# Second attention: half rotation by transfers, products at steps 3, 5, 8 and 10, output halves in the next turn

### What does this kernel compute?

```python
def rotate_half(x):
    x1 = x[..., ::2]
    x2 = x[..., 1::2]
    return jnp.stack((-x2, x1), axis=-1).reshape(x.shape)

def apply_rope(t):
    ...
    return t * cos + rotate_half(t) * sin

h = rms_norm(x, norm_weight)
q, k, v = jnp.split(h @ w_qkv.T, 3, axis=-1)
...
q = apply_rope(q)
k = apply_rope(k)
...
k = jnp.concatenate([pm, k], axis=2)
v = jnp.concatenate([pm, v], axis=2)
scores = jnp.einsum('bhid,bhjd->bhij', q, k) * scale
scores = jnp.where(causal, scores, jnp.finfo(scores.dtype).min)
attn = jax.nn.softmax(scores, axis=-1)
out = jnp.einsum('bhij,bhjd->bhid', attn, v)
return out.transpose(0, 2, 1, 3).reshape(b, n, heads * dim_head) @ w_out.T
```

### Which lines change?

Before, VectorE multiplies a projection in `sa` by the cosine into `t1`, and exchanges neighbouring rows with a stream shuffle from `sa` into `sh`; the sine product of the query is GpSimd's, that of the key VectorE's. After, ScalarE copies the projection from `sa` into `t1` at steps 1 (query) and 3 (key), which frees the buffer; two transfers for each exchange even and odd rows from `t1` into `sh`; VectorE forms the cosine products in place at steps 3 and 10, the sine products at 5 and 8, and both sums at step 13. Both output halves are divided (steps 0 and 2) and projected (steps 1 and 5) in the next turn. Two of the copies that split the rotated query and key change places. Matmuls are the same in number and size. The semaphore for `sa` counts VectorE's releases alone, so that ring has a second counter (`sav`).

```diff
-    SUMS_AT, NORM_AT, OUT_AT = 7, (9, 1), (11, 3)
-    STACKS_AT = {0: [(0, 0)], 1: [(0, 1)], 2: [(1, 1), (0, 2)], 3: [(1, 0)], 4: [(1, 2)], 5: [(0, 3)], 6: [(1, 3)]}
+    SUMS_AT, NORM_AT, OUT_AT = 7, (0, 2), (1, 5)
+    STACKS_AT = {0: [(0, 0)], 1: [(0, 1)], 2: [(0, 2), (1, 1)], 3: [(1, 0)], 4: [(1, 2)], 5: [(0, 3)], 6: [(1, 3)]}
     STACK_NO = {piece: k + 1 for k, piece in enumerate(x for m in sorted(STACKS_AT) for x in STACKS_AT[m])}
-    SIN_AT, ROPE_AT = 6, (7, 13)
+    RAW_AT = {1: 0, 3: 1}
+    COS_AT, SIN_AT, ROPE_AT = {3: 0, 10: 1}, {5: 0, 8: 1}, 13
+    RECIP_AT = 0
     SA_USES = 2 * (1 + 2 + 2 * len(USES) + 2)
+    SAV_USES = SA_USES - 4
     ST_USES = 2 * (2 * NB + 2 + 2)
...
         sa_full, sa_free, st_full, st_free = sem("sa_full"), sem("sa_free"), sem("st_full"), sem("st_free")
-        sin_done, rope_done, stack_done, ql_done, kl_done = sem("sin_done"), sem("rope_done"), sem("stack_done"), sem("ql_done"), sem("kl_done")
+        rope_done, stack_done, ql_done, kl_done = sem("rope_done"), sem("stack_done"), sem("ql_done"), sem("kl_done")
         m_done, pv_done, add_done = sem("m_done"), sem("pv_done"), sem("add_done")
         vpm_done = sem("vpm_done")
-        sin_k_done = sem("sin_k_done")
+        raw_done, cos_done, sin_done = sem("raw_done"), sem("cos_done"), [sem("sin_done0"), sem("sin_done1")]
+        swap_done = [sem("swap_done0"), sem("swap_done1")]
...
+            def swapped(n, t):
+                sp.wait_ge(raw_done, n * 2 + t + 1)
+                for a in range(2):
+                    sp.dma_start(sh[t][a::2, :], t1[t][1 - a::2, :]).then_inc(swap_done[t], 16)
             def body(n, p, before, ahead):
                     return
+                if ahead is not None:
+                    for t in range(2):
+                        swapped(ahead, t)
                 for m in range(NB):
...
                 load_w(p, p)
+            for t in range(2):
+                swapped(0, t)
             pairs(sp, body, (st,))
...
         def _(pe):
-            sar, str_ = Ring(TURNS - 1, SA_USES), Ring(TURNS - 1, ST_USES)
-            def sa_use():
-                use, r = sar.next()
-                wait_if(pe, sa_free, use - 1)
+            sar, sav, str_ = Ring(TURNS - 1, SA_USES), Ring(TURNS - 1, SAV_USES), Ring(TURNS - 1, ST_USES)
...
+            freed = [(sa_free, 0), (sa_free, 0)]
+            def sa_use(raw=None):
+                _, r = sar.next()
+                wait_if(pe, *freed[-2])
+                freed.append((sa_free, sav.next()[0] + 1) if raw is None else (raw_done, raw))
                 return sa[r]
...
                 pe.wait_ge(w_ready[p], n // 2 * 32 + 32)
-                s = sa_use()
+                s = sa_use(n * 2 + t + 1)
                 for c in range(2):
...
             def body(n, p, before, ahead):
+                if before is not None:
+                    freed[:] = [(sa_free, sav.count() - 1), (sa_free, sav.count())]
                 uses = {}
...
                         proj_qk(ahead, 1 - p, QK_AT[m])
-                    if past is not None and m == OUT_AT[1]:
-                        proj_out(past, 1)
+                    if past is not None and m in OUT_AT:
+                        proj_out(past, OUT_AT.index(m))
                     if before is not None and m == SUMS_AT:
                         sums(before, 0)
-                    if before is not None and m == OUT_AT[0]:
-                        proj_out(before, 0)
                     if n is not None and m == TURN_AT[0]:
...
                 if n is None:
-                    proj_out(before, 1)
+                    for c in range(2):
+                        proj_out(before, c)
...
             proj_v(0, 0, lambda: None)
-            pairs(pe, body, (sar, str_))
+            pairs(pe, body, (sar, sav, str_))
...
         def _(act):
-            st = Ring(TURNS - 1, ST_USES)
+            st, sar = Ring(TURNS - 1, ST_USES), Ring(TURNS - 1, SA_USES)
...
                 if j == 0:
-                    wait_if(act, oT_done, n * 2 + c - 1)
                     out = esum[c][:, h, :]
...
+            def raw(n, t, use, r):
+                act.wait_ge(sa_full, use + 1)
+                wait_if(act, rope_done, (n - 1) * 2 + t + 1)
+                nc.scalar.activation(t1[t][:], sa[r][:], ACT.Copy).then_inc(raw_done, 1)
             act.preload_act_table_set("natural_log_exp_and_others")
             def body(n, p, before, ahead):
+                qk_uses = []
+                if ahead is not None:
+                    qk_uses.append(sar.next())
+                if second(before) is not None:
+                    sar.next()
+                if ahead is not None:
+                    qk_uses.append(sar.next())
+                for _ in range((2 * len(USES) if n is not None else 0) + (second(before) is not None) + (ahead is not None)):
+                    sar.next()
                 for m in range(NB):
...
                             use = exps(before, h, m)
-                    if m == 0 and second(before) is not None:
+                    if m == RECIP_AT and second(before) is not None:
...
                         reciprocals(0, logarithms(before, 0))
+                    if ahead is not None and m in RAW_AT:
+                        raw(ahead, RAW_AT[m], *qk_uses[RAW_AT[m]])
                     if n is not None:
...
-            pairs(act, body, (st,))
+            for t in range(2):
+                raw(0, t, *sar.next())
+            sar.next()
+            pairs(act, body, (st, sar))
...
         def _(dve):
-            sar, st = Ring(TURNS - 1, SA_USES), Ring(TURNS - 1, ST_USES)
+            sar, sav, st = Ring(TURNS - 1, SA_USES), Ring(TURNS - 1, SAV_USES), Ring(TURNS - 1, ST_USES)
...
                 dve.wait_ge(sa_full, use + 1)
-                return sa[r], use
-            def rotate(n, t):
-                s, use = full()
-                nc.vector.tensor_tensor(t1[t][:], s[:], rope[:, 0, :], ALU.mult)
-                nc.vector.stream_shuffle(sh[t][:], s[:], swap).then_inc(sa_free, 1)
-                return use
-            def sine_k(n, use):
-                dve.wait_ge(sa_free, use + 1)
-                nc.vector.tensor_tensor(sh[1][:], sh[1][:], rope[:, 1, :], ALU.mult).then_inc(sin_k_done, 1)
+                return sa[r], sav.next()[0]
+            def cosine(n, t):
+                dve.wait_ge(swap_done[t], n * 32 + 32)
+                nc.vector.tensor_tensor(t1[t][:], t1[t][:], rope[:, 0, :], ALU.mult).then_inc(cos_done, 1)
+            def sine(n, t):
+                dve.wait_ge(swap_done[t], n * 32 + 32)
+                nc.vector.tensor_tensor(sh[t][:], sh[t][:], rope[:, 1, :], ALU.mult).then_inc(sin_done[t], 1)
             def roped(n, t):
-                if t == 0:
-                    dve.wait_ge(sin_done, n + 1)
-                else:
-                    dve.wait_ge(sin_k_done, n + 1)
+                dve.wait_ge(cos_done, n * 2 + t + 1)
+                dve.wait_ge(sin_done[t], n + 1)
+                if t == 1:
                     wait_if(dve, kl_done, n * 2)
...
                     if ahead is not None and m in QK_AT:
-                        k_use = rotate(ahead, QK_AT[m])
-                    if ahead is not None and m == SIN_AT:
-                        sine_k(ahead, k_use)
-                    if ahead is not None and m in ROPE_AT:
-                        roped(ahead, ROPE_AT.index(m))
-                    if past is not None and m == NORM_AT[1]:
-                        normalise(past, 1)
-                    if past is not None and m == OUT_AT[1]:
-                        add_out(past, 1)
-                    if before is not None and m == NORM_AT[0]:
-                        normalise(before, 0)
-                    if before is not None and m == OUT_AT[0]:
-                        add_out(before, 0)
+                        sar.next()
+                    if ahead is not None and m in SIN_AT:
+                        sine(ahead, SIN_AT[m])
+                    if ahead is not None and m in COS_AT:
+                        cosine(ahead, COS_AT[m])
+                    if ahead is not None and m == ROPE_AT:
+                        for t in range(2):
+                            roped(ahead, t)
+                    if past is not None and m in NORM_AT:
+                        normalise(past, NORM_AT.index(m))
+                    if past is not None and m in OUT_AT:
+                        add_out(past, OUT_AT.index(m))
                     if n is not None and m in TURN_AT:
...
                 if n is None:
-                    normalise(before, 1)
-                    add_out(before, 1)
+                    for c in range(2):
+                        normalise(before, c)
+                        add_out(before, c)
             for t in range(2):
-                k_use = rotate(0, t)
-            sine_k(0, k_use)
+                sar.next()
+                cosine(0, t)
+                sine(0, t)
             for t in range(2):
```

(36 more changed lines are left out.)

### What did one profiled run look like?

The page is one execution under the profiler, slowest core; times in us unless marked ns, Lnnn a source line. Parts: engine busy times, 40 slices in busy tenths (PEclk is TensorE's granted clock), DMA queues, the critical chain, the costliest instruction groups (busy, mean ns, idle before and its releaser), DMA issues. The chain is left out here.

```text
span 2874.3 us, 46482 instructions
## 1 busy us (share of the span) xinstructions
PE 2566.0 (89%) x14656; PEld 1450.5 (50%) x14656; DVE 2144.6 (75%) x3564; ACT 1621.7 (56%) x2716; POOL 412.6 (14%) x544
## 2 busy tenths in 40 slices
PE   4788888888586589999999999999999969999998
PEld 2111111111553345555555555555555548888888
DVE  5999999999665699888988899888998632222232
ACT  2899999999331145555555555555555434444343
POOL 0000000000332222221222112221222000000000
PEclk7899999999897789999999999999999979999999
DMA  5411011100000100000000000000000010000000
GB/s 158 95 34 34 21 29 33 33 16 1 2 8 9 43 21 12 21 20 20 19 11 20 20 20 10 20 20 20 20 10 20 1 66 5 5 5 5 5 5 8
DMA packets 37991, 66.48 MB, mean 23 GB/s; under 512 B 4957, under 2 KB 22502, under 8 KB 37386
## 3 DMA queue, kind: packets, MB, share of 16 engines
q1 hardware_dynamic: 37898, 65.24, 8.1%
HBM read 37.70 MB, written 10.49 MB: 17 GB/s over the span
## 5 line engine op out<-in xcount | busy, mean ns | idle before, releaser
L357 DVE TENSOR_REDUCE s_neg_max<-s_scores 128x1 f32<-128x1024 f32 x512 | 598.3, 1215 | 37.5 <-PE s_scores L298 30.3
L382 ACT ACTIVATE s_exps<-s_scores,s_neg_max 128x1024 f32<-128x1024 f32 x512 | 568.8, 1113 | 59.2 <-DVE s_neg_max L357 55.9
L1202 ACT ACTIVATE s_exps<-s_scoresT 128x512 f32<-128x512 f32 (+3 forms) x640 | 279.5, 466 | 263.8 <-PE s_scoresT L1083 132.6
L1290 DVE TENSOR_REDUCE s_max<-s_scores 128x1 f32<-128x132 f32 (+7 forms) x512 | 369.8, 752 | 42.2 <-PE s_scores L1053 38.2
L298 PE MATMUL s_scores<-s_q_stack,s_k_stack 96*128 96x512 bf16 x1024 | 315.0, 394 | 84.9 <-ACT s_exps L382 50.2
L1330 DVE TENSOR_TENSOR s_exp_sum<-s_exp_sum,s_exps 128x1024 f32<-128x1024 f32 (+4 forms) x384 | 344.0, 896 | 14.2 <-PE s_outT L1105 7.2
L1079 PE MATMUL s_scoresT<-s_q,s_kHH 128*128 128x512 f32 (+3 forms) x768 | 329.5, 429 | 3.6 <-ACT s_exps L1202 1.6
L1583 ACT ACTIVATE s_hT<-s_ps_h,s_b 128x512 f32<-128x512 f32 x288 | 193.0, 688 | 232.7 <-PE s_ps_h L1516 231.9
L1670 DVE SCALAR_TENSOR_TENSOR s_acc<-s_ps_o,s_gates,s_acc 128x128 f32<-128x128 f32 x256 | 72.1, 345 | 308.7 <-PE s_ps_o L1529 308.7
L312 PE MATMUL s_post_acc<-s_exps,s_v_scaled 128*32 128x512 f32 x2048 | 277.3, 615 | 22.5 <-ACT post L372 21.8
L298 PEld LDWEIGHTS s_scores<-s_q_stack,s_k_stack 96*128 96x128 bf16 x1024 | 61.1, 98 | 427.7 <-ACT s_exps L382 376.9
(11 more groups left out here) (196 smaller groups left out, 3789.6 us busy)
## 6 DMA issues: line engine op xcount, KB each, us to landing
s_h_batch<-hT SPq DMA_DIRECT2D x32, 512.0 KB, 3.3
s_q_stack<-q_parts SPq DMA_DIRECT2D x48, 192.0 KB
s_k_stack<-k_parts SPq DMA_DIRECT2D x48, 192.0 KB
s_w<-qkv_wT SPq DMA_DIRECT2D x32, 192.0 KB, 2.4
k_parts<-s_qk_parts SPq DMA_DIRECT2D x40, 128.0 KB, 2.4
q_parts<-s_qk_parts SPq DMA_DIRECT2D x24, 128.0 KB, 2.4
s_w<-w1T SPq DMA_DIRECT2D x1, 2304.0 KB, 9.0
s_w<-w2T SPq DMA_DIRECT2D x1, 2304.0 KB
```

The lines of the kernel that those rows point to most:

```text
L357: nc.vector.tensor_reduce(nm[:, u % RING, h:h + 1], ps[n % RING][:], AX, ALU.max, negate=True).then_inc(max_ready, 1)
L382: nc.scalar.activation(e[:, u % RING, h, :], ps[n % RING][:], ACT.Exp, bias=nm[:, u % RING, h:h + 1], accum_out=den[:, u % RING, h:h + 1]) ...
L1202: nc.scalar.activation(out[:, 0:n_q], stp[r][:, 0:n_q], ACT.Exp, scale=SCALE).then_inc(st_free, 1)
L1290: last = nc.vector.tensor_reduce(dst, src, AX, ALU.max)
```

### How fast was the old version?

| what | value |
|---|---|
| time, median of 3 runs | 2877.7 us (2874.68 to 2878.0) |
| the profiled execution, its own time | 2876.7 us |
| its span in the profile | 2874.3 us |
| busy over the span | PE 2566.0, DVE 2144.6, ACT 1621.7, POOL 412.6 us |
| granted TensorE clock, mean | 0.955 of full |

### What did the forecast say?

TensorE was taken as the limit of the second attention, busy 39.85 of 40.28 us a turn. A gain of 12.5 us less 5 us at the ends, summed as 7 us less, gave 2870 us, between 2858 and 2884.

### Faster or slower?

Change in run time: -0.63%.

The changed kernel takes 2857.64 us (median of 4 runs, 2854.58 to 2862.6) against 2876.31 us of the kernel before on the same chip: a ratio of 0.9937, 95% interval 0.9919 to 0.9955, or 18.7 us less. The profiled execution took 2862.6 us itself, the slowest of the four; its span is 2860.8 us.

The account below looks back on a forecast made before the run.

Parts of the forecast that it names:

- 12.5 us from the turns: Steady turns of the second attention: about 30 turns each give back TensorE's 0.42 us wait, 12.5 us in all.
- 5 us at the ends: First pair's exposed transfers, and both halves divided and projected after the last turn: an estimated 5 us against the gain.
- TensorE's idle 0.42 us a turn: Projection of the second output half: waits 0.42 us for a buffer VectorE's shuffle still reads; all of it counted as gain.
- off the path: VectorE in a turn: busy 36.23 of 40.28 us, so its net 1.4 us less work was not counted.
- the strongest way to a slower kernel: VectorE's added work after the first maximum: a delayed maximum holds TensorE 0.5 us a turn, 2888 us; slower had chance 0.22.

### Why was the prediction right in direction and too small?

The forecast was 2870 us, faster, by 12.5 us from the turns less 5 us at the ends. The kernel is faster, but by 18.7 us, more than twice as much; 2857.64 us is just below the range's low end of 2858. The main cause of the measured outcome is a shorter steady turn: 39.97 us instead of 40.31, 9.8 us over 29 turns in the profiles. The next is the last turn with the drain, the work left when no turn follows: 67.2 us instead of 74.1.

**The turn's gain: about right in size, for a reason only half right.** The prediction read TensorE's idle 0.42 us a turn as a wait for VectorE's shuffles and gave all of it back. The wait is gone, but others came, so idle time fell by 0.10 us only. The larger part comes from a place that the page counts as busy: a wait for ScalarE's exponentials at step 2, 0.24 us a turn, which the prediction did not have. The moved output half fills it, not the new rotation: the four matmuls there took 431 ns on average before and 370 after, 370 with the halves moved and the old rotation, 429 with the new rotation and the halves in their old places. The term measured 9.8 us instead of 12.5; that it came so near is in part luck, as the gain left out made up for most of the new waits.

**VectorE's work does count; the prediction had it off the path.** It judged by the busy time of a whole turn, 36.23 us of 40.28. Through the middle of a turn, where maxima, sums and products alternate, VectorE has hardly any slack. With the two shuffles kept on VectorE in place of the transfers, VectorE is busy 2.0 us more a turn, and the changed kernel's turn went from 39.97 to 42.02 us, 2925.8 us in all. With two unneeded products added to the kernel before, VectorE is busy 2.7 us more, and the turn went from 40.31 to 44.13 us (one run); part of that cost is a granted clock of 0.96. So taking the shuffles off VectorE wasn't a side effect; without it the change loses.

**The parts need each other.** With the output halves moved but the rotation left on VectorE the kernel took 2939.8 us: the moved projection stands between the two projections that share its ring of two buffers, and TensorE waits 1.3 us a turn for a shuffle to free one and 1.2 us for the maxima of the persistent keys. With the rotation changed but the halves left at steps 9 and 11 it took 2925.5 us: four products now stand in the middle of the turn beside the division and addition of a half, and TensorE waits for ScalarE's copy (8.8 us in 500), for maxima (8.6) and for an addition (4.8). Each part makes room for what the other adds. The prediction named this overload as the strongest way to a slower kernel; the moved halves are what prevents it. Its price of 2888 us doesn't follow from its own terms (0.5 us on each of 30 turns, on top of 2870, is 2885), and where the overload came, a turn cost 1.8 us more.

**The ends: the opening as put, the last turn wrong in sign.** The prediction took 5 us from the gain for the exposed transfers and the two halves at the end. The opening alone grew by 5.0 us. Part of that is the exposed transfer, 2.95 us from the end of ScalarE's first copy to VectorE's first product; with two shuffles in its place the opening was no shorter (66.8 us to the second pair, against 65.3), as they take 2.6 us of VectorE there. The rest was not separated. The end became 6.9 us shorter, so the ends together gave 1.9 us instead of costing 5. The last turn projects no next pair; before, TensorE stood idle there for 1.29 us, and the granted clock was 0.59 over 8 us behind it. In the changed kernel the moved half fills the place and the clock stays at 1.00. With that half pushed back from step 1 to step 4 in the last turn alone, the gap of 1.29 us, the lower clock (0.53) and 5.9 us came back in the trace. That kernel took 2866.5 us, 8.9 more, but this number doesn't confirm the 5.9 us: its runs had mean granted clocks of 0.951 to 0.956, which the fall itself lowers a little, the changed kernel's 0.955 to 0.959, and in two runs at 0.955 it took 2862.2 and 2863.8 us, the changed kernel at 0.955 2862.6. The Trainium skill, page "TensorE: Matmul & The Clock Gate", section "What's actually happening", has the lower clock as the default, which activity lifts; the trace with the half pushed back agrees, as the clock was at 1.00 again 12 us behind the gap with TensorE busy.

Which gap brings a lower clock is not shown. All four profiles with the gap of 1.29 us have one behind it. But behind a gap of 0.94 us in the last turn the clock fell to 0.57 over 4 us where only the halves were moved, and behind one of 0.93 us it stayed at 1.00 where only the last turn was filled; the drain's gaps of 0.73 and 1.07 us were followed by 0.79 over 8 us in the kernel before and by 1.00 in the changed one.

**What stays open.** Filling the last turn in the kernel before kept the clock up too, yet the whole time was unchanged (2873.5 us, ratio 0.9998, 0.9989 to 1.0007). So the last turn's share of the 18.7 us isn't settled. The profiled pair, both at a mean granted clock of 0.955, took 2876.7 and 2862.6 us, 14.1 apart, and in it the parts that the change touches give 11.7 us (9.8 and 6.9 less 5.0). The other three runs of the changed kernel had a clock of 0.957 to 0.959 and took 2854.6 to 2859.9 us; the kernel before took 2878 us at 0.953 and 2869 to 2871 at 0.958 in its 23 later runs. So what the 18.7 us has above 14.1 goes with the clock of those runs; that the change raised it isn't shown, and four runs of the changed kernel are few. The 2.4 us between 11.7 and 14.1 lie outside the parts that the change touches.

### What carries over to other kernels?

An engine's busy share over a turn says little about its slack where it feeds a ring of two buffers: read the stretch in which it runs without idle time, and price work added there in full (here 2.0 us more work made the turn 2.05 us longer). A change that moves work between engines can be a set of parts that each lose alone, so neither a part's loss nor the whole's gain tells what the other does. Look at the first and last turns of a pipeline by themselves: work moved into the last one can fill a gap that is followed by a lower clock. And compare whole times at the same mean clock before a few us are given to a cause.

### What did the runs show of the hardware that was not expected?

A product of two SBUF tiles on VectorE takes longer while GpSimd works: the cosine product of step 3 took 1.94 us, that of step 10, with GpSimd idle, 1.22. Three lines of the changed kernel's timeline:

```profile
1537.22 2.39 POOL L1435 TENSOR_TENSOR s_kL<-s_qk,s_kHH 64x1024 fp32r<-64x1024 f32 x1
...
1538.75 1.94 DVE L1302 TENSOR_TENSOR s_t_cos<-s_t_cos,s_rope 128x1024 f32<-128x1024 f32 x1
...
1559.61 1.22 DVE L1302 TENSOR_TENSOR s_t_cos<-s_t_cos,s_rope 128x1024 f32<-128x1024 f32 x1
```

GpSimd's instruction ends at 1539.61, and VectorE's ends 1.08 us later. The Trainium skill, page "SBUF — State Buffer", section "SBUF: two separate sides", says that a VectorE operation with two SBUF inputs and a GpSimd operation that reads SBUF share a pair of ports, and that the one that starts later waits for the whole of the other; this trace and the added product of 2.31 us agree.
